# A GRU and a transformer block on eight cores: order of the first loads, of the second half of x, and of the side work in the recurrence

## The chip, the cores and the metric

The kernel runs on the 8 cores of one Trainium2 chip. Each core works on 8 of the 64 sequences and doesn't talk to the others. The metric is the device time in microseconds of the slowest core, as the median of several executions. A profiled execution gives one trace for each core.

## What is computed

The input x is 64 sequences x 64 steps x 512. First a GRU runs over each sequence, its output is added to x, and then comes a transformer block conditioned on a vector, whose output is added too:

```python
def cell(h, x):
    gi = x @ W_ih + b_ih
    gh = h @ W_hh + b_hh
    i_r, i_z, i_n = jnp.split(gi, 3, axis=-1)
    h_r, h_z, h_n = jnp.split(gh, 3, axis=-1)
    r = jax.nn.sigmoid(i_r + h_r)
    z = jax.nn.sigmoid(i_z + h_z)
    n = jnp.tanh(i_n + r * h_n)
    return (1.0 - z) * n + z * h
...
x = x + gru(cond, x)                       # 64 steps, one after another
ada = timestep_embed @ ada_w + ada_b       # shift, scale, gate, twice
x1 = _ln(x) * (1.0 + scale1) + shift1      # then attention over 16 heads
...                                        # then layer norm, two ffn products, gelu
```

All arrays are float32.

## The kernel before, in words

Each core holds its x as xT (128 partitions x 4 chunks of k x 64 steps x 8 sequences, 1 MB). A product with a large weight is done in three terms: both factors are split in a high part (a cast to fp32r, made by ScalarE) and a low part (the rest, made by a subtraction on another engine), and TensorE does high x high, high x w_lo and x_lo x high, four products of 256 columns each. Weights come in pieces of 128 x 512 (256 KB) into six raw slots, `raw`; a "conv" step casts a piece to w_hi (ScalarE, L661) and subtracts it to w_lo (VectorE, L834), which frees the raw slot; 16 slots hold the results.

**Before the recurrence.** SyncE issues all loads from one queue (L485 to L530): the first 32 steps of x in two chunks of 256 KB, the pieces of W_ih (12, `in_wih`) with the small bias columns between them, the recurrence weights `whh` in four chunks of 768 KB, then the second 32 steps of x in one load, then more bias columns, and then the pieces of later units. The load of piece n waits until piece n - 6 has been converted. Meanwhile TensorE does WARM = 4 products of constants (L1016), then the twelve units ("G", 0, c) of the input product of the first 32 steps (L935, twelve groups of the three terms). ScalarE does, in this order, the casts of the two chunks of x, four conversions, and then in turn the copy of unit c out of its bank to gi (L668) and the conversion of piece c + 4. There are three banks, so unit c waits for the copy of unit c - 3.

**The recurrence.** Each of the 64 steps does 32 products with `whh` in two halves (x2 = 0 and 1), in the trace as 64 records (L1033), each half followed by a chain: VectorE transposes the gates (L789, L790), ScalarE does the sigmoid (L637) and 1 - z (L640), VectorE a scan (L797), ScalarE the tanh (L643), VectorE the new state h (L813). GpSimd adds h to x (L564). Every fourth step VectorE seeds the bank of the next four steps with gi and a bias (L779, L780).

What each engine does beside the steps is made by `plan()`: a list for each step with halves ("part") of units: the G units of the second 32 steps of x (`late`, 24 halves), the A units of the conditioning (`ada`, 12 halves, L953, taken out by VectorE at L845 and L850), from step 43 on first units of attention, and at 48 places the stages of three layer norms (centring on VectorE is L457). `in_turn` is the order of the halves, one for each free step from step 1 on. Conversions of further pieces stand at the odd steps from FIRST_CONV = 5 on, where a slot is free. Every engine runs through the same list in its own program, in order.

The second half of x is cast by ScalarE behind step 0 (L650, two operations of 128 x 512) and its low part is made by GpSimd behind step 0 (L571, two operations). It goes into the same x_hi and x_lo that held the first half.

After step 63 come the rest of attention and the two ffn products; they are the same in both kernels.

## Time and profile before

| | us |
|---|---|
| median of 3 runs | 565.19 (565.15 to 565.25) |
| profiled execution | 565.63 |
| its span, slowest core (7) | 563.8 |
| spans of the cores | 562.2 to 563.8 |

| engine | busy us | share of the span |
|---|---|---|
| TensorE (PE) | 543.9 | 96% |
| VectorE (DVE) | 320.1 | 57% |
| ScalarE (ACT) | 254.4 | 45% |
| GpSimd (POOL) | 61.0 | 11% |

The span is from the first to the last instruction of a core; the execution's own time is 1.8 us longer. A busy share is an average over stages with different limits, so what a change in one stage is worth is read from that stage: from the order in time of the engines there, and from the wait that ends last.

### The profile page before, as it was taken

The page shows a single profiled execution, that of the slowest core. Times are in us where ns is not written, and L with a number is a line of the kernel's source. Part 1 is how long each engine was busy: PE and PEld are TensorE (multiplying, and loading weights), DVE is VectorE, ACT ScalarE, POOL GpSimd, SP SyncE. Part 2 cuts the span into 40 slices and gives each one's busy share as a digit, 9 for nine tenths or more (in the row PEclk, how much of TensorE's full clock was granted, in tenths as well). Part 3 has the DMA queues.
Part 4 walks back from the last instruction along what each step waited for, and adds up shares of the span by engine and source line. Part 5 has one row for each costly group of instructions (what it writes and reads, how often), then busy time and mean ns, then how long its engine had stood idle before and what let it go on. Part 6 is the DMA issues. An engine that isn't in the chain of part 4 may idle for free.

```text
span 563.8 us, 17483 instructions; the slowest of 8 cores (562.2 to 563.8 us)
## 1 busy us (share of the span) xinstructions
PE 543.9 (96%) x7124; PEld 477.5 (85%) x7124; DVE 320.1 (57%) x1003; ACT 254.4 (45%) x837; POOL 61.0 (11%) x125
## 2 busy tenths in 40 slices
PE   5989999999988999999999999999999999999997
PEld 4978888888877888888998888888888999998886
DVE  5345666666676656665344667237426687674224
ACT  4535555555554444554451823423443247665110
POOL 1020000110001001100000000000000663000041
PEclk8899999999999999999999999999999999999999
DMA  6870332111234200000051335332331202260002
GB/s 179 222 241 2 115 80 75 40 42 40 70 103 133 78 3 2 3 3 3 1 151 63 111 110 151 84 85 76 94 95 38 76 3 76 76 184 3 1 0 75
DMA packets 23184, 42.09 MB, mean 75 GB/s; under 512 B 3520, under 2 KB 4800, under 8 KB 23104
## 3 DMA queue, kind: packets, MB, share of 16 engines
q1 hardware_dynamic: 23104, 40.97, 25.2%
q8 instruction: 56, 0.92, 0.7%
q14 instruction: 24, 0.20, 0.1%
HBM read 39.92 MB, written 1.05 MB: 73 GB/s over the span
## 4 chain that ended last, share of the span: by engine, by line
PE 62%; DVE 2%; ACT 1%; issue 1%; POOL 0%; DVEq 0%; ACTq 0%; POOLq 0%
PE ps_u L935 46%; PE ps_gates_odd L1033 6%; PE ps_gates_even L1033 4%; PE ps_gates_odd L1095 2%; PE ps_gates_even L1066 1%; PE ps_ln L1118 1%; PE ps_gates_even L1076 1%; PE ps_ln L1125 0%; DVE normed_lo L476 0%; DVE ln_centered L469 0%; PE ps_gates_odd L1118 0%; ACT w_hi L661 0%; PE ps_gates_odd L1125 0%; ACT ln_centered L740 0%; DVE ps_u L882 0%
## 5 line engine op out<-in xcount | busy, mean ns | idle before, releaser
L834 DVE TENSOR_TENSOR w_lo<-raw,w_hi 128x512 fp32r<-128x512 f32 x108 | 74.3, 697 | 61.7 <-ACT w_hi L661 60.5
L1033 PE MATMUL ps_gates_even<-whh,h 128*32 128x192 f32 x2048 | 90.8, 329 | 6.0 <-DVE h L813 4.7
L1033 PE MATMUL ps_gates_odd<-whh,h 128*32 128x192 f32 x2048 | 90.8, 329 | 1.5 <-DVE h L813 1.5
L1033 PEld LDWEIGHTS ps_gates_even<-whh,h 128*32 128x32 f32 x2048 | 77.4, 138 | 14.2 <-DVE h L813 6.0
L1033 PEld LDWEIGHTS ps_gates_odd<-whh,h 128*32 128x32 f32 x2048 | 77.3, 138 | 8.7 <-DVE h L813 3.1
L637 ACT ACTIVATE rz<-rz_turned 128x32 f32<-128x32 f32 x128 | 30.5, 238 | 106.0 <-DVE rz_turned L789 99.5
L661 ACT CAST w_hi<-raw 128x512 fp32r<-128x512 f32 x108 | 64.5, 616 | 1.6 <-PE ps_u L935 1.3
L935 PE MATMUL ps_u<-normed_hi,w_hi 128*128 128x256 f32 (+1 forms) x288 | 59.5, 328 | 0.7 <-DVE normed_lo L476 0.5
L935 PE MATMUL ps_u<-normed_hi,w_lo 128*128 128x256 f32 (+1 forms) x288 | 59.1, 322 | 0.0
L935 PE MATMUL ps_u<-normed_lo,w_hi 128*128 128x256 f32 (+1 forms) x288 | 56.5, 318 | 0.0
L935 PEld LDWEIGHTS ps_u<-normed_hi,w_lo 128*128 128x128 f32 x288 | 44.9, 189 | 6.4 <-issue 2.5
L935 PEld LDWEIGHTS ps_u<-normed_hi,w_hi 128*128 128x128 f32 x288 | 43.6, 189 | 7.5 <-issue 3.2
L935 PEld LDWEIGHTS ps_u<-normed_lo,w_hi 128*128 128x128 f32 x288 | 44.4, 189 | 3.8
L564 POOL TENSOR_TENSOR residual<-xT,h 128x32 f32<-128x32 f32 x64 | 19.6, 307 | 231.8 <-DVE h L813 231.8
L935 PE MATMUL ps_u<-at_hi,w_hi 128*128 128x256 f32 (+1 forms) x180 | 38.6, 336 | 0.8 <-ACT at_hi L691 0.8
L935 PE MATMUL ps_u<-at_hi,w_lo 128*128 128x256 f32 (+1 forms) x180 | 37.4, 329 | 0.0
L935 PE MATMUL ps_u<-at_lo,w_hi 128*128 128x256 f32 (+1 forms) x180 | 37.4, 329 | 0.0
L789 DVE STREAM_TRANSPOSE rz_turned<-ps_gates_odd 128x128 f32<-128x128 f32 x64 | 20.3, 317 | 29.5 <-PE ps_gates_odd L1033 27.6
L797 DVE TENSOR_TENSOR_SCAN an<-rz,hn_in 128x32 f32<-128x32 f32 x128 | 29.8, 233 | 11.7
L813 DVE TENSOR_TENSOR_SCAN h<-omz,n_zh 128x32 f32<-128x32 f32 x128 | 26.1, 204 | 13.8 <-ACT n_zh L643 13.6
L789 DVE STREAM_TRANSPOSE rz_turned<-ps_gates_even 128x128 f32<-128x128 f32 x64 | 20.2, 316 | 24.0 <-PE ps_gates_even L1033 22.5
L935 PEld LDWEIGHTS ps_u<-at_hi,w_hi 128*128 128x128 f32 x180 | 28.0, 188 | 4.4 <-ACT at_hi L691 1.0
(135 smaller groups left out, 761.5 us busy)
## 6 DMA issues: line engine op xcount, KB each, us to landing
raw<-in_w SPq DMA_DIRECT2D x32, 256.0 KB, 2.7
raw<-in_ada SPq DMA_DIRECT2D x24, 256.0 KB, 3.4
raw<-in_wq SPq DMA_DIRECT2D x16, 256.0 KB, 2.8
raw<-in_wk SPq DMA_DIRECT2D x16, 256.0 KB, 3.0
raw<-in_wv SPq DMA_DIRECT2D x16, 256.0 KB, 2.8
raw<-in_wo SPq DMA_DIRECT2D x16, 256.0 KB, 3.0
raw<-in_wih SPq DMA_DIRECT2D x12, 256.0 KB, 4.8
whh<-in_whh SPq DMA_DIRECT2D x4, 768.0 KB, 11.5
```

The costliest lines, as they stand in the source:

```text
L564: nc.gpsimd.tensor_tensor(by_half(xr[:, :, :, s]), by_half(xT[:, :, s, :]), h_now(s + 1), ALU.add).then_inc(s_xr, 1)
L637: nc.scalar.activation(rz[x2][:, :, :, :, 1], gates, ACT.Sigmoid).then_inc(s_rz[x2], 1)
L661: nc.scalar.copy(piece(w)[0][:], src[:]).then_inc(s_w_hi, 1)
L789: nc.vector.transpose(turned[x2][:], rows[:, 0:4]).then_inc(s_turned[x2], 1)
L797: nc.vector.tensor_tensor_scan(flat(an[x2][:]), flat(rz[x2][:, 0]), flat(hn_in[x2][:, rows_of(s)]), 0.0, ALU.mult, ALU.add).then_inc(s_an[ ...
L813: nc.vector.tensor_tensor_scan(flat(h[(s + 1) % ROWS][:, x2, rows_of(s + 1)]), flat(omz[x2][:]), flat(n_zh[x2][:]), 0.0, ALU.mult, ALU.add ...
L834: nc.vector.tensor_tensor(piece(w)[1][:], src[:], piece(w)[0][:].bitcast(F32), ALU.subtract).then_inc(s_w_lo, 1)
L935: last = nc.tensor.matmul(to, a, b, start=(n == 0 and k == 0), stop=(n == 2 and k == KC - 1))
L1033: last = nc.tensor.matmul(ps_gates[s // ROWS % 2][j * QUARTER:(j + 1) * QUARTER, x2], h[s % ROWS][:, k // 2, :, k % 2, 1], whh[:, k, j, x2 ...
L1066: last = nc.tensor.matmul(ps_s[e * T:(e + 1) * T, col:col + T], qT[q % 2][:, 2 * c + e, b * T:(b + 1) * T], kT[q % 2][:, 2 * c + e, b * T: ...
L1076: last = nc.tensor.transpose(ps_pt[:, k * P:(k + 1) * P], soft[n % 2][:, k * P:(k + 1) * P], ident[:])
L1095: last = nc.tensor.matmul(ps_pv[s][half * T:(half + 1) * T, to], v_sb[q % 2][keys, 2 * m + i, d:d + T], pT[n % 2][keys, col:col + T], star ...
```

## The change

Five things are changed.

- SyncE loads x in two whole chunks (512 KB each, all 64 steps) with one weight piece behind each, and three of the four loads of `whh` stand between pairs of weight pieces; the fourth stands behind the last piece.
- The cast of the second chunk of x (first 32 steps) stands behind the first weight conversion on ScalarE, its subtraction likewise on VectorE.
- WARM is 7.
- The second half of x is cast by ScalarE in two parts, behind steps 0 and 1, and the low parts are made by VectorE behind steps 1 and 2 in place of GpSimd. The first A unit moves to steps 1 and 2, and the late G units begin at step 3.
- Conversions beside the recurrence start at step 4 and may stand at any step but those with s % 4 == 2 and those in which VectorE has work of a layer norm.

```diff
-WARM = 4
+WARM = 7
...
-FIRST_CONV = 5
+FIRST_CONV = 4
...
-    in_turn = late[:5] + ada[0:2] + late[5:9] + ada[2:4] + late[9:] + ada[4:]
+    in_turn = ada[0:2] + late[:8] + ada[2:4] + late[8:] + ada[4:]
...
+    dve_norm = {SLOT * (slot + 1) + PACE[stage] for slot in range(T // SLOT - 1) for stage in ("center", "scale", "norm", "shift", "low")}
+    conv_steps = [s for s in range(FIRST_CONV, T) if s % ROWS != 2 and s not in dve_norm]
...
-        if s >= FIRST_CONV and s % 2 and todo and (todo[0] < W_SLOTS or last_use[todo[0] - W_SLOTS] in ended):
+        if s in conv_steps and todo and (todo[0] < W_SLOTS or last_use[todo[0] - W_SLOTS] in ended):
...
             for n in range(2):
-                sp.dma_start(xT[:, 2 * n:2 * n + 2, 0:EARLY], x[:, 2 * n:2 * n + 2, 0:EARLY]).then_inc(s_x[n], 16)
-            for ld in loads[:3]:
+                sp.dma_start(xT[:, 2 * n:2 * n + 2], x[:, 2 * n:2 * n + 2]).then_inc(s_x[n], 16)
+                load(loads[n])
+            for ld in loads[2:4]:
                 load(ld)
...
-            for ld in loads[3:3 * KC]:
+            for ld in loads[4:RAW_SLOTS]:
                 load(ld)
-            for k in range(KC):
+            for k in range(3):
                 sp.dma_start(whh[:, k], whh_d[:, k]).then_inc(s_whh[k], 16)
-            sp.dma_start(xT[:, :, EARLY:], x[:, :, EARLY:]).then_inc(s_x[2], 16)
+                for ld in loads[RAW_SLOTS + 2 * k:RAW_SLOTS + 2 * k + 2]:
+                    load(ld)
+            sp.dma_start(whh[:, 3], whh_d[:, 3]).then_inc(s_whh[3], 16)
...
-                    if s == 0:
-
-                        x_flat = xT[:].rearrange("p c t b -> p c (t b)")
-                        for n in range(2):
-                            two = slice(2 * n, 2 * n + 2)
-                            pool.wait_ge(s_x_hi, n + 3)
-                            nc.gpsimd.tensor_tensor(x_lo[:, two], x_flat[:, two, EARLY * SEQ:], x_hi[:, two].bitcast(F32), ALU.subtract)\
-                                .then_inc(s_x_lo, 1)
...
-                    if s == 0:
-
-                        act.wait_ge(s_x[2], 16)
-                        for n in range(2):
-                            nc.scalar.copy(x_hi[:, 2 * n:2 * n + 2], x_flat[:, 2 * n:2 * n + 2, EARLY * SEQ:]).then_inc(s_x_hi, 1)
+                    if s < 2:
+                        if s == 0:
+                            act.wait_ge(s_unit, done(("G", 0, 3 * KC - 1)))
+                        nc.scalar.copy(x_hi[:, 2 * s:2 * s + 2], x_flat[:, 2 * s:2 * s + 2, EARLY * SEQ:]).then_inc(s_x_hi, 1)
...
+                    if w == 0:
+                        early_x(1)
...
+                    if 0 < s < 3:
+
+                        n = s - 1
+                        two = slice(2 * n, 2 * n + 2)
+                        dve.wait_ge(s_x_hi, n + 3)
+                        nc.vector.tensor_tensor(x_lo[:, two], x_flat[:, two, EARLY * SEQ:], x_hi[:, two].bitcast(F32), ALU.subtract)\
+                            .then_inc(s_x_lo, 1)
                     if s % ROWS == 2 and s + 2 < T:
                         seed(s // ROWS + 1)
...
-                last = nc.tensor.matmul(ps_gates[n // 2][:, n % 2], mean_of[:], ones[:], start=True, stop=True)
+                last = nc.tensor.matmul(ps_gates[n // 2 % 2][:, n % 2], mean_of[:], ones[:], start=True, stop=True)
```

`early_x(n)` holds, on ScalarE, the wait for chunk n of x and its cast, and on VectorE the wait for that cast and the subtraction, as the loops before had them.

Three places show how the order of the instructions moves. The first is SyncE's queue from its start. Before:

```order
L507 DMA xT<-in_x 128x2x256 x2
L504 DMA raw<-in_wih 128x512 x3
L511 DMA b_ih_cols<-in_b_ih 128x12
L511 DMA b_hh_cols<-in_b_hh 128x12
L512 DMA condT<-in_cond 128x32
L504 DMA raw<-in_wih 128x512 x9
L516 DMA whh<-in_whh 128x1536 x4
L517 DMA xT<-in_x 128x4x256
```

and now, where a row of x is twice as long:

```order
L509 DMA xT<-in_x 128x1024
L506 DMA raw<-in_wih 128x512
L509 DMA xT<-in_x 128x1024
L506 DMA raw<-in_wih 128x512 x3
...
L506 DMA raw<-in_wih 128x512 x2
L519 DMA whh<-in_whh 128x1536
L506 DMA raw<-in_wih 128x512 x2
L519 DMA whh<-in_whh 128x1536
L506 DMA raw<-in_wih 128x512 x2
L519 DMA whh<-in_whh 128x1536
L506 DMA raw<-in_wih 128x512 x2
L522 DMA whh<-in_whh 128x1536
```

The last two weight pieces stood behind loads of x and of weight pieces alone, and now stand behind three loads of `whh` as well; the load of the second half of x has gone into the first two.

The second is VectorE behind step 2 of the recurrence, from the last state of the step to the first operations of step 3. Before:

```order
L813 SCALAR_TENSOR_TENSOR h<-omz,n_zh 128x32
L779 STREAM_TRANSPOSE ps_gates_odd<-gi 128x2x128
L780 STREAM_TRANSPOSE ps_gates_odd<-hn_bias 128x2x64
L789 STREAM_TRANSPOSE rz_turned<-ps_gates_even 128x128
L790 STREAM_TRANSPOSE hn_in<-ps_gates_even 128x2x32
```

and now:

```order
L815 SCALAR_TENSOR_TENSOR h<-omz,n_zh 128x32
L835 TENSOR_TENSOR xT_lo<-xT,xT_hi 128x512
L781 STREAM_TRANSPOSE ps_gates_odd<-gi 128x2x128
L782 STREAM_TRANSPOSE ps_gates_odd<-hn_bias 128x2x64
L855 STREAM_TRANSPOSE ada_turned<-ps_u 128x128
L860 SCALAR_TENSOR_TENSOR adaT<-ada_turned,ada_b_cols 128x32
L791 STREAM_TRANSPOSE rz_turned<-ps_gates_even 128x128
L792 STREAM_TRANSPOSE hn_in<-ps_gates_even 128x2x32
```

The subtraction of x stands ahead of the seeds and the two operations of the first A unit behind them. (The scans L797 and L813 carry another name in the order than in the profile.)

The third is VectorE behind step 33, from the last state of the step to the transposes of step 34. Before:

```order
L813 SCALAR_TENSOR_TENSOR h<-omz,n_zh 128x32
L834 TENSOR_TENSOR w_lo<-raw,w_hi 128x512
L845 STREAM_TRANSPOSE ada_turned<-ps_u 128x128
L850 SCALAR_TENSOR_TENSOR adaT<-ada_turned,ada_b_cols 128x32
L457 TENSOR_TENSOR ln_centered<-residual,ln_mean 128x512
L789 STREAM_TRANSPOSE rz_turned<-ps_gates_even 128x128
```

and now:

```order
L815 SCALAR_TENSOR_TENSOR h<-omz,n_zh 128x32
L855 STREAM_TRANSPOSE ada_turned<-ps_u 128x128
L860 SCALAR_TENSOR_TENSOR adaT<-ada_turned,ada_b_cols 128x32
L459 TENSOR_TENSOR ln_centered<-residual,ln_mean 128x512
L791 STREAM_TRANSPOSE rz_turned<-ps_gates_even 128x128
```

The conversion has gone from this step.

## Rows read from the trace of the kernel before

**Rows 1.** Cores: span and mean granted clock of TensorE, core 7

```profile
core 7: 563.8 us, clock 0.992
```

**Rows 2.** Timeline of TensorE, core 7, before the recurrence: start, us, what, idle before

```profile
3.87 1.49 PE L1016 MATMUL ps_gates_odd<-ones,mean_of 128*128 128x192 f32 x4
9.78 1.19 PE L935 MATMUL ps_u<-xT_hi,w_hi 128*128 128x256 f32 x4 [4.42 <-ACT w_hi L661]
...
12.64 1.05 PE L935 MATMUL ps_u<-xT_hi,w_hi 128*128 128x256 f32 x4
...
17.05 0.64 PE L935 MATMUL ps_u<-xT_hi,w_hi 128*128 128x256 f32 x4
...
29.95 0.64 PE L935 MATMUL ps_u<-xT_lo,w_hi 128*128 128x256 f32 x4
31.85 2.84 PE L1033 MATMUL ps_gates_even<-whh,h 128*32 128x192 f32 x64 [1.25 <-DVE ps_gates_even L780]
```

**Rows 3.** Windows, core 7: length, busy us of PE, PEld, DVE, ACT, POOL, granted clock, DMA share, GB/s

```profile
0.00:8.00 8.00, 2.93 (x8) 2.42 (x8) 3.24 (x8) 2.10 (x3) 1.36 (x10) 1.00 0.61 142
8.00:12.00 4.00, 2.22 (x9) 2.16 (x10) 2.87 (x11) 3.09 (x5) 0.78 (x1) 0.66 0.82 258
12.00:20.00 8.00, 8.00 (x53) 8.00 (x53) 3.33 (x6) 3.93 (x8) 0.00 (x0) 0.74 0.73 174
20.00:28.00 8.00, 8.00 (x66) 8.00 (x65) 3.15 (x5) 4.80 (x10) 0.00 (x0) 0.90 1.03 256
28.00:34.00 6.00, 4.75 (x73) 4.43 (x76) 0.88 (x3) 1.34 (x5) 0.00 (x0) 0.97 1.02 330
```

**Rows 4.** DMA issues, core 7, 2.55 to 3.05 and 19.2 to 19.7: us to landing

```profile
raw<-in_wih SPq DMA_DIRECT2D x2, 256.0 KB, 7.6
...
whh<-in_whh SPq DMA_DIRECT2D x1, 768.0 KB, 14.1
```

**Rows 5.** Timeline of TensorE, core 4, second half of step 0

```profile
31.96 1.54 PE L1033 MATMUL ps_gates_even<-whh,h 128*32 128x192 f32 x32 [0.53 <-DMA whh<-in_whh]
```

**Rows 6.** Timeline of ScalarE, core 7: three casts, one copy of a G unit

```profile
9.06 1.93 ACT L661 CAST w_hi<-raw 128x512 fp32r<-128x512 f32 x3
...
12.88 0.47 ACT L668 ACTIVATE gi<-ps_u,gi_bias 128x256 f32<-128x256 f32 x1 [1.04 <-PE ps_u L935]
```

**Rows 7.** Timeline of TensorE, core 7: steps 1 to 3, and 33 to 35

```profile
35.36 2.84 PE L1033 MATMUL ps_gates_even<-whh,h 128*32 128x192 f32 x64 [0.68 <-DVE h L813]
...
39.77 2.84 PE L1033 MATMUL ps_gates_even<-whh,h 128*32 128x192 f32 x64 [0.67 <-DVE h L813]
...
43.44 2.84 PE L1033 MATMUL ps_gates_even<-whh,h 128*32 128x192 f32 x64
...
153.70 2.84 PE L1033 MATMUL ps_gates_even<-whh,h 128*32 128x192 f32 x64
...
157.21 2.84 PE L1033 MATMUL ps_gates_even<-whh,h 128*32 128x192 f32 x64 [0.24 <-DVE h L813]
...
161.50 2.84 PE L1033 MATMUL ps_gates_even<-whh,h 128*32 128x192 f32 x64 [1.01 <-DVE h L813]
```

**Rows 8.** Timeline of VectorE, core 7: scan of step 1, before step 3, behind step 33

```profile
37.91 1.27 DVE L797 TENSOR_TENSOR_SCAN an<-rz,hn_in 128x32 f32<-128x32 f32 x1
...
44.29 0.28 DVE L780 STREAM_TRANSPOSE ps_gates_odd<-hn_bias 128x128 f32<-128x128 f32 x1
45.37 0.32 DVE L789 STREAM_TRANSPOSE rz_turned<-ps_gates_even 128x128 f32<-128x128 f32 x1 [0.80 <-PE ps_gates_even L1033]
...
158.35 0.69 DVE L834 TENSOR_TENSOR w_lo<-raw,w_hi 128x512 fp32r<-128x512 f32 x1 [0.39 <-ACT w_hi L661]
158.96 0.31 DVE L845 STREAM_TRANSPOSE ada_turned<-ps_u 128x128 f32<-128x128 f32 x1
...
159.47 0.69 DVE L457 TENSOR_TENSOR ln_centered<-residual,ln_mean 128x512 f32<-128x512 f32 x1
```

**Rows 9.** Timeline of GpSimd, core 7, behind step 0

```profile
36.54 2.56 POOL L571 TENSOR_TENSOR xT_lo<-xT,xT_hi 128x512 fp32r<-128x512 f32 x2
```

More of the change, by code:

```diff
@@ L321, in build @@
         s_const, s_cols, s_cond = sem("s_const"), sem("s_cols"), sem("s_cond")
-        s_x = [sem(f"s_x_{n}") for n in ("early0", "early1", "late")]
+        s_x = [sem(f"s_x_{n}") for n in ("first", "second")]
         s_h0 = sem("s_h0")
@@ L558, in _ @@
                         pool.wait_ge(s_x[1], 16)
-                    if s == EARLY:
-                        pool.wait_ge(s_x[2], 16)
                     for x2 in range(2):
@@ L614, in _, with early_x @@
             x_flat = xT[:].rearrange("p c t b -> p c (t b)")
-            for n in range(2):
+            def early_x(n):
                 act.wait_ge(s_x[n], 16)
                 nc.scalar.copy(x_hi[:, 2 * n:2 * n + 2], x_flat[:, 2 * n:2 * n + 2, 0:EARLY * SEQ]).then_inc(s_x_hi, 1)
+            early_x(0)
             def input_part(x2, s):
@@ L645, in _ @@
                             input_part(x2, s + 1)
-                    if s == 0:
-                        act.wait_ge(s_x[2], 16)
-                        for n in range(2):
-                            nc.scalar.copy(x_hi[:, 2 * n:2 * n + 2], x_flat[:, 2 * n:2 * n + 2, EARLY * SEQ:]).then_inc(s_x_hi, 1)
+                    if s < 2:
+                        if s == 0:
+                            act.wait_ge(s_unit, done(("G", 0, 3 * KC - 1)))
+                        nc.scalar.copy(x_hi[:, 2 * s:2 * s + 2], x_flat[:, 2 * s:2 * s + 2, EARLY * SEQ:]).then_inc(s_x_hi, 1)
                     if s == T - 1:
@@ L760, in _, with early_x @@
             x_flat = xT[:].rearrange("p c t b -> p c (t b)")
-            for n in range(2):
+            def early_x(n):
                 two = slice(2 * n, 2 * n + 2)
@@ L764, in _ @@
                 nc.vector.tensor_tensor(x_lo[:, two], x_flat[:, two, 0:EARLY * SEQ], x_hi[:, two].bitcast(F32), ALU.subtract).then_inc(s_x_lo, 1)
+            early_x(0)
             halves = lambda t: t[:].rearrange("p (x g c) -> p x g c", x=2, g=3)
@@ L835, in _ @@
                     if w == 0:
+                        early_x(1)
                         dve.wait_ge(s_cols, 32)
```

## The prediction

> **What bounds the kernel now.** Read the cores first. The slowest core, number 7, ends at 563.8 us with a mean granted clock of 0.992 [rows 1], and the profiled execution took 565.63 us, 1.8 us more than its span and 0.44 us above the median of 565.19. I work on core 7 and carry differences over to the median.
>
> Second, TensorE in order of time [rows 2]. The four warm-up products of core 7 run until 5.36 us (3.87 + 1.49), then the engine idles 4.42 us for the first weight piece. From 9.78 us it does the twelve early G units: 36 groups of four products. The groups begin at half pace (1.05 us busy each), at 17.05 us they are at 0.64 us, and the group that starts at 17.05 is the tenth, the one at 29.95 the last: 26 groups in 12.90 us, 0.50 us apart (0.475 without the stretch near 24 us where the clock was granted below full). The recurrence starts at 31.85 us, 1.90 us after the start of the last group: its own 0.64 us and 1.25 us for the copy of gi and the seeds.
>
> Third, the windows of the transfers [rows 3]. Core 7 moved 1.14 MB until 8 us, 2.17 until 12, only 1.39 MB more until 20 (the queue stood still because the raw slots wait for conversions), and from 20 us on it is saturated: DMA share above 1, 256 GB/s at first and 330 later, 288 on average until 34 us.
>
> Fourth, when transfers land [rows 4]. The third weight piece, issued near 2.7 us, landed 7.6 us later. The last recurrence weight, issued near 19.3 us, took 14.1 us and landed near 33.4: core 7 needed it at about that time, after the first 32 records of step 0. Core 4 really stood 0.53 us for it [rows 5]. So the start is bound by TensorE, with the transfers right behind it.
>
> Fifth, the recurrence step by step [rows 7]. A step with half a G unit beside it takes 3.67 us (39.77 to 43.44) and TensorE sets it; a step with half an A unit takes 3.51 us (153.70 to 157.21), and then the chain through VectorE and ScalarE sets it. Step 1 took 4.41 us (35.36 to 39.77) and the step from 157.21 took 4.29.
>
> **The change, part by part.**
>
> *Later first product.* SP now issues 512 KB of x, a weight piece, and 512 KB of x. The first product needs both casts of x. Ahead of the end of the second chunk stand 1.31 MB in the queue, exactly what stood ahead of the end of the third weight piece before (2 x 0.26 + 3 x 0.26), so I let it land when that one did: 10.3 us [rows 4]. With a cast of about 0.6 us (three take 1.93 us in a row [rows 6]) the first product starts at 10.9 us instead of 9.78: **+1.15 us**. With the same number of slow groups, the eleventh unit, whose first group started about 27.5 us (29.95 less five groups), would start at 28.6.
>
> *Weights behind recurrence weights.* Pieces 10 and 11 now stand behind 1.05 MB of x and three of the four 0.79 MB recurrence chunks: 6.32 MB of the queue end with piece 10, where before it was about 3.4 MB. What is the delay between a place in the queue and landing? The last recurrence chunk stood at 6.85 MB and landed near 33.4 us, when core 7 had moved 3.56 + 13.4 x 0.288 = 7.42 MB: 0.57 MB. So piece 10 lands when 6.89 MB are moved. The order now keeps the queue full, since behind each waiting piece a large chunk is already in flight; so from 12 us I take the saturated 288 GB/s: 12 + (6.89 - 2.17) / 0.288 = 28.4 us. ScalarE takes its queue in order: cast of piece 10, and only then the copy of G unit 7 out of its bank (0.47 us [rows 6]), for which G unit 10 waits because there are three banks. So unit 10 starts at 28.4 + 1.1 = 29.5 us, not 28.6, and the recurrence at 29.5 + 5 x 0.475 + 1.90 = 33.8 us: **+1.95 us** against 31.85, the 1.15 within it. The bounds are the two rates of core 7 itself [rows 3]. At 330 GB/s piece 10 lands at 26.3 us and gates nothing: +1.15. At 256 it lands at 30.4: +3.95. I take the middle because it is the mean over a long saturated stretch. The last recurrence chunk (7.37 + 0.57 MB) lands at 32.0 us: no wait there.
>
> *Three more warm-up products.* 0.36 us each (3.87 to 5.36 for four): they end at 6.45 us. TensorE then idles until 10.9: 4.45 us, as long as the 4.42 us after which core 7 ran at half pace [rows 2]. I take nothing for it; what it could give is a rival below.
>
> *Second half of x.* Before, ScalarE cast it after step 0 and GpSimd subtracted it in two operations (2.56 us from 36.54 [rows 9]). Beside them VectorE's scan at 37.91 took 1.27 us [rows 8] where it otherwise takes 0.23, and step 1 took 4.41 us instead of 3.67. Without GpSimd on it that goes: **-0.74 us**. What comes instead is VectorE's own: 0.69 us after step 1 and after step 2. After step 1 it fits (a gap of more than 1 us). After step 2 the queue of VectorE now holds the subtraction, the seeds of the next rows and the two operations of the first A unit, which moved from steps 6 and 7 to 1 and 2. Before, 0.80 us of idle were left behind the seeds [rows 8], 0.16 less beside an A unit (3.67 - 3.51). New work is 0.61 for the subtraction (158.35 to 158.96) and 0.51 for A (158.96 to 159.47): 1.12 - 0.64 = 0.48 us late, step 3 takes 3.99 us instead of 3.67: **+0.32 us**. The same numbers of G and A halves stand in steps 1 to 7, so their order costs nothing else. Bounds: 0 if the seeds overlap, +0.64 if both subtractions hurt.
>
> The Trainium skill has a rule for that scan ("SBUF — State Buffer", section "Who interferes with whom"): VectorE and GpSimd share one port pair, and who comes second is blocked for the whole instruction. By that rule the 1.27 us is GpSimd's instruction and not VectorE's load, so all of it goes; the trace agrees as far as one scan shows it.
>
> *Conversions elsewhere.* They now begin at step 4, keep off steps with seeds or with VectorE's layer norm work, and so step 33 loses its own. There VectorE did w_lo, two operations of A and the centring in a row from 158.35 [rows 8], the next transposes came late and TensorE stood 1.01 us [rows 7]. Without w_lo's 0.61 and the cast of 0.6 ahead of it, the step goes from 4.29 to 3.51 us: **-0.78 us** (bounds 0 and -0.78). Conversions beside A units at steps 11 and 12 could cost up to 0.1 each; I take 0. What converts in the G steps hides behind TensorE's 3.67 us.
>
> **Sum.** +1.95 - 0.74 + 0.32 - 0.78 = +0.75 us. 565.63 + 0.75 = 566.4 for a profiled execution, and 565.19 + 0.75 = **565.9 us** for the median. Case one, with its bounds: 565.1 to 567.2.
>
> **The rivals.**
>
> *Two: a slower share of the transfers* (slower than before). Place: the cast of piece 10 on ScalarE, with the copies of units 7 and 8 behind it. At 256 GB/s for the slowest core the sum is +2.75: 567.9 us. For it: core 7 had just that rate from 20 to 28 us, and now all eight cores draw without a pause earlier. It decides (over 0.2%) from about +1.13 us, where piece 10 lands after 28.8 us, a rate under 281 GB/s. Against: others drew more later.
>
> *Three: the inputs come in time and only the late start is left.* At 330 GB/s: +1.15 - 1.20 = -0.05, 565.1 us.
>
> *Four: the clock stays up* (faster). The warm-up now ends at 6.45, and core 7's granted clock was full in the windows before 8 us and fell afterwards. If it held, the nine slow groups, which took 17.05 - 9.78 = 7.27 us, would take 4.28 and give back 3.0 us. With transfers at 330 GB/s the recurrence would then start at 26.3 + 1.1 + 2.4 + 1.90 = 31.7 us: -0.15 - 1.20 = -1.35, **563.8 us**. Without the faster transfers piece 10 gates anyway, and case one is back. Against it speaks that the idle time stays as long as it was; that the change does not do what it says of TensorE is thus what I expect.
>
> The Trainium skill ("TensorE: Matmul & The Clock Gate", "What's actually happening") says that the low clock is the default and activity releases it; by that rule three more products could be enough on some cores, and the result would be case four's 563.8 us where transfers allow it. The idle rows say no for core 7.
>
> **How the numbers follow.** Case one 0.50, two 0.15, three 0.15, four 0.20. A measurement can tell about 0.2%, 1.13 us, from no change: the borders are 564.06 and 566.32. Four gives faster 0.19; of case one about a third lies above 566.3, which with two makes slower 0.32; the rest, 0.49, is within. The range takes case four's value as lower end and leaves out most of case two: 563.8 to 567.5.
>
> **What would show it.** In the new trace of the slowest core: first G product near 10.9 us; an idle gap of TensorE of about 1 us before unit 10 put down to ScalarE or a transfer of in_wih; the recurrence starting near 33.8; step 1 at 3.5; the scan of step 1 at 0.23 us; step 3 near 4.0; the step after 33 at 3.5. Wrong if pieces 10 and 11 land before 27 us, or if the G groups run at full pace from the first.

## The result, and the profile after

The changed kernel takes 566.96 us, the median of its runs, where the kernel before took 565.75 in the same session. The ratio is 1.0024, with an interval of 1.0015 to 1.0032: slower by 0.24%, some 1.4 us. That lies inside the range on record (563.8 to 567.5) and 1.1 us above the number (565.9). It is just beyond the 0.2% within which "same" had the largest chance, so the case that came is the one called slower, which had 0.32; the interval reaches to both sides of that border. The number 565.9 was reckoned from the 565.19 us of the first runs. In the session of the result the kernel before was at 565.75, so about half of the 1.1 us is the base and half the change itself. In some executions the cores of one die show a lower granted clock and take some per cent longer: they are counted in the medians, and left out of the ratios, the intervals and the figures by core.

The profiled execution took 568.14 us, 1.2 above the median, so its slowest core shows more harm than the usual execution has. The spans of the slowest core and of the middle of each die:

```profile
core 6: 566.3 us, clock 0.994
...
die 0 (median of its cores): 563.3 us, clock 0.993
die 1 (median of its cores): 563.0 us, clock 0.995
```

Core 6 stands 3 us behind the middle of its die. In the kernel before the slowest core stood at 563.8 us [rows 1], and its other seven at 562.2 to 563.4. So there are two things to explain: what all cores lost, and what one core lost on top.

TensorE of core 6 before and in the first steps of the recurrence (start, us, what, idle before), to be laid beside [rows 2] and the first part of [rows 7]:

```profile
6.43 0.85 PE L1026 MATMUL ps_gates_odd<-ones,mean_of 128*128 128x192 f32 x2
10.65 1.03 PE L945 MATMUL ps_u<-xT_hi,w_hi 128*128 128x256 f32 x4 [3.38 <-ACT xT_hi L613]
...
14.82 0.74 PE L945 MATMUL ps_u<-xT_hi,w_lo 128*128 128x256 f32 x4 [0.58 <-DVE w_lo L843]
...
25.06 0.74 PE L945 MATMUL ps_u<-xT_hi,w_hi 128*128 128x256 f32 x4 [0.47 <-ACT gi L667]
...
30.02 0.74 PE L945 MATMUL ps_u<-xT_hi,w_hi 128*128 128x256 f32 x4 [1.85 <-ACT gi L667]
30.59 0.63 PE L945 MATMUL ps_u<-xT_hi,w_lo 128*128 128x256 f32 x4
31.07 0.84 PE L945 MATMUL ps_u<-xT_lo,w_hi 128*128 128x256 f32 x4
...
33.41 1.05 PE L945 MATMUL ps_u<-xT_lo,w_hi 128*128 128x256 f32 x4
35.72 2.84 PE L1043 MATMUL ps_gates_even<-whh,h 128*32 128x192 f32 x64 [1.25 <-DVE ps_gates_even L782]
39.23 2.84 PE L1043 MATMUL ps_gates_even<-whh,h 128*32 128x192 f32 x64 [0.68 <-DVE h L815]
...
42.74 2.84 PE L1043 MATMUL ps_gates_even<-whh,h 128*32 128x192 f32 x64 [0.24 <-DVE h L815]
...
46.25 2.84 PE L1043 MATMUL ps_gates_even<-whh,h 128*32 128x192 f32 x64 [0.24 <-DVE h L815]
```

The warm-up now runs until 7.28 us (6.43 + 0.85). The first product starts at 10.65. Six groups before the end, at 30.02, the eleventh unit (unit 10) starts after 1.85 us of idle time that ends with ScalarE's copy of gi. Then something happens that [rows 2] has nothing of: after two groups at full pace the rest run at half pace again, 1.05 us busy each. The recurrence starts at 35.72 us, where core 7 before started at 31.85.

ScalarE of the same core shows who made TensorE wait:

```profile
24.01 0.62 ACT L658 CAST w_hi<-raw 128x512 fp32r<-128x512 f32 x1 [3.18 <-DMA raw<-in_wih]
24.54 0.47 ACT L667 ACTIVATE gi<-ps_u,gi_bias 128x256 f32<-128x256 f32 x1
...
28.97 0.62 ACT L658 CAST w_hi<-raw 128x512 fp32r<-128x512 f32 x1 [3.08 <-DMA raw<-in_wih]
29.50 0.47 ACT L667 ACTIVATE gi<-ps_u,gi_bias 128x256 f32<-128x256 f32 x1
```

The second pair is the predicted chain: the cast of piece 10 waits 3.08 us for its transfer, and the copy of unit 7, whose products had long been done, stands behind it in ScalarE's queue. The first pair is the same pattern one recurrence chunk earlier, at pieces 8 and 9; it costs TensorE the 0.47 us at 25.06.

The windows of core 6 (length, busy us of PE, PEld, DVE, ACT, POOL, granted clock, DMA share, GB/s), as in [rows 3]:

```profile
0.00:8.00 8.00, 4.85 (x14) 4.34 (x14) 3.12 (x8) 2.71 (x4) 1.37 (x10) 1.00 0.65 164
8.00:12.00 4.00, 1.35 (x7) 1.38 (x8) 1.73 (x7) 1.25 (x4) 0.00 (x0) 0.85 0.93 261
12.00:20.00 8.00, 7.42 (x54) 7.13 (x54) 4.23 (x10) 5.16 (x10) 0.81 (x1) 0.86 0.90 267
20.00:28.00 8.00, 7.53 (x63) 7.28 (x61) 2.02 (x3) 2.36 (x5) 0.00 (x0) 1.00 0.98 285
28.00:34.00 6.00, 4.15 (x25) 3.98 (x24) 1.38 (x2) 2.72 (x6) 0.00 (x0) 0.78 0.96 331
31.00:35.00 4.00, 3.46 (x18) 3.17 (x17) 0.20 (x1) 1.16 (x3) 0.00 (x0) 0.57 0.90 334
```

The transfers do run without the stop that the kernel before had between 12 and 20 us (267 GB/s instead of 174). From 31 to 35 us the mean granted clock is 0.57: the clock went from its upper level (2.4 GHz) to its lower (1.2 GHz) right behind the idle time.

VectorE of core 6 in steps 1 and 2, the rows that answer to [rows 8]:

```profile
41.78 0.23 DVE L799 TENSOR_TENSOR_SCAN an<-rz,hn_in 128x32 f32<-128x32 f32 x1
...
43.56 0.67 DVE L835 TENSOR_TENSOR xT_lo<-xT,xT_hi 128x512 fp32r<-128x512 f32 x1
44.67 0.32 DVE L791 STREAM_TRANSPOSE rz_turned<-ps_gates_even 128x128 f32<-128x128 f32 x1 [0.44 <-PE ps_gates_even L1043]
...
46.91 0.67 DVE L835 TENSOR_TENSOR xT_lo<-xT,xT_hi 128x512 fp32r<-128x512 f32 x1
47.50 0.45 DVE L781 STREAM_TRANSPOSE ps_gates_odd<-gi 128x256 f32<-128x256 f32 x1
...
48.53 0.31 DVE L791 STREAM_TRANSPOSE rz_turned<-ps_gates_even 128x128 f32<-128x128 f32 x1
```

The scan of step 1 takes 0.23 us where it took 1.27, and step 1 takes 3.51 us (39.23 to 42.74) where it took 4.41. The first subtraction ends 0.44 us before VectorE is needed. Step 3 takes 3.79 us on core 0 (43.47 to 47.26). Later, around step 34, the same core 6 (rows as in [rows 7]):

```profile
160.42 2.84 PE L1043 MATMUL ps_gates_even<-whh,h 128*32 128x192 f32 x64 [0.24 <-DVE h L815]
...
163.93 1.37 PE L1043 MATMUL ps_gates_even<-whh,h 128*32 128x192 f32 x28 [0.24 <-DVE h L815]
```

The step behind 33 takes 3.51 us (160.42 to 163.93) instead of 4.29.

**Where it went.** What lies behind the recurrence's start can be read as span less start. On the slowest cores it is 563.8 - 31.85 = 531.95 us before and 566.3 - 35.72 = 530.58 now, so 1.4 us were won in the steps. The start itself differs from core to core. Sorted, the eight cores' starts before are 29.18, 29.73, 29.90, 29.97, 30.10, 30.42, 30.77 and 31.85 us, and now 30.93, 31.02, 31.21, 31.75, 32.71, 32.94, 33.48 and 35.72. The middle moved from 30.04 to 32.23, by 2.2 us; the last by 3.9. Less the 1.4 won, the last of this execution loses 2.5 us (566.3 - 563.8). The other cores won more behind their start: step 0 took 3.51 us on all cores now, and before 3.82 to 4.28 on six of the eight (3.51 on core 7). So the middle core of this pair of profiles loses only 0.4 us (spans of 562.8 and 563.2). The time is that of the last.

**The profile of before was itself an unusual one.** In it the granted clock stood at 0.81 for a stretch on every core: some 15 us on cores 0 to 3, from 21 or 22 us on, and 5 us on cores 4 to 7. None of the other twelve profiles of this case has that. A window of core 7, and on core 0 the whole of step 0 and the first half of step 1:

```profile
24.00:25.00 1.00, 1.00 (x10) 1.00 (x10) 0.65 (x1) 0.59 (x2) 0.00 (x0) 0.81 0.87 227
```

```profile
30.42 3.39 PE L1033 MATMUL ps_gates_even<-whh,h 128*32 128x192 f32 x64 [1.25 <-DVE ps_gates_even L780]
34.48 1.80 PE L1033 MATMUL ps_gates_even<-whh,h 128*32 128x192 f32 x32 [0.68 <-DVE h L813]
```

The groups stand 0.53 us apart in that stretch instead of 0.475, which makes the starts before some 0.5 to 0.8 us late (an estimate from these two figures and the length of the stretch), and the 64 records of step 0 are busy for 3.39 us on core 0 instead of 2.84. A second profile with the same instructions up to step 3, that of e8 below, has no such stretch: its starts are 28.84 to 30.07 us with the middle at 29.50. Against that one the middle of the changed kernel moved by 2.7 us.

### The profile page after: what moved, and what is told of

Same layout as the page of the kernel before. It is cut to its first block, busy times and chain, and to the rows that moved or that the text cites. A ratio compares the mean times of both kernels' runs of the same rounds, so it can differ in the third digit from the quotient of the medians.

```text
span 566.3 us, 17494 instructions; the slowest of 8 cores (561.9 to 566.3 us)
## 1 busy us (share of the span) xinstructions
PE 545.9 (96%) x7130; PEld 479.0 (85%) x7130; DVE 320.9 (57%) x1005; ACT 254.0 (45%) x837; POOL 60.2 (11%) x123
## 3 DMA queue, kind: packets, MB, share of 16 engines
HBM read 39.92 MB, written 1.05 MB: 72 GB/s over the span
## 4 chain that ended last, share of the span: by engine, by line
PE 62%; DVE 2%; ACT 1%; issue 1%; POOL 0%; DVEq 0%; ACTq 0%; POOLq 0%
PE ps_u L945 46%; PE ps_gates_odd L1043 6%; PE ps_gates_even L1043 4%; PE ps_gates_odd L1105 2%; PE ps_gates_even L1076 1%; PE ps_ln L1128 1%; PE ps_gates_even L1086 1%; PE ps_ln L1135 0%; DVE normed_lo L478 0%; DVE ln_centered L471 0%; PE ps_gates_odd L1128 0%; ACT w_hi L658 0%; PE ps_gates_odd L1135 0%; ACT ln_centered L739 0%; DVE ps_u L892 0%
## 5 line engine op out<-in xcount | busy, mean ns | idle before, releaser
L567 POOL TENSOR_TENSOR residual<-xT,h 128x32 f32<-128x32 f32 x64 | 21.2, 332 | 231.7 <-DVE h L815 231.7
L799 DVE TENSOR_TENSOR_SCAN an<-rz,hn_in 128x32 f32<-128x32 f32 x128 | 28.8, 225 | 13.0 <-ACT rz L635 1.7
## 6 DMA issues: line engine op xcount, KB each, us to landing
whh<-in_whh SPq DMA_DIRECT2D x4, 768.0 KB, 10.5
```

The costliest lines, as they stand in the source:

```text
L567: nc.gpsimd.tensor_tensor(by_half(xr[:, :, :, s]), by_half(xT[:, :, s, :]), h_now(s + 1), ALU.add).then_inc(s_xr, 1)
L799: nc.vector.tensor_tensor_scan(flat(an[x2][:]), flat(rz[x2][:, 0]), flat(hn_in[x2][:, rows_of(s)]), 0.0, ALU.mult, ALU.add).then_inc(s_an[ ...
```

## The experiments

Every run lists the spans of all eight cores. The median over all cores and executions of a kernel says what the usual core does; the median of the slowest core is what the time follows. I use both, since the rare late core hides small effects:

| kernel | median us | ratio to before [interval] | usual core, us | slowest core, us |
|---|---|---|---|---|
| before, in the three sessions of experiments | 566.06, 566.02, 565.38 | | 562.7, 562.6, 562.4 | 564.2, 564.2, 563.6 |
| changed kernel | 566.96 | 1.0024 [1.0015, 1.0032] | 563.4 | 565.0 |
| e1 two pieces first | 565.08 | 0.9987 [0.9975, 0.9999] | 562.2 | 563.2 |
| e2 x in halves | 567.42 | 1.0022 [1.0009, 1.0035] | 563.1 | 565.4 |
| e3 warm-up 4 | 567.56 | 1.0023 [1.0010, 1.0036] | 563.4 | 565.3 |
| e4 old conversion steps | 568.09 | 1.0034 [1.0020, 1.0048] | 564.0 | 566.3 |
| e5 old loads, new steps | 564.52 | 0.9976 [0.9965, 0.9986] | 561.3 | 562.7 |
| e6 halves, pieces first | 564.13 | 0.9967 [0.9954, 0.9980] | 561.4 | 562.4 |
| e7 low part on GpSimd | 567.88 | 1.0026 [1.0011, 1.0042] | 564.3 | 565.8 |
| e8 new conversion steps alone | 565.31 | 0.9985 [0.9971, 0.9999] | 561.7 | 563.4 |
| e9 = e6, warm-up 20 | 564.46 | 0.9984 [0.9973, 0.9994] | 561.3 | 562.7 |
| e10 = e6, warm-up 4 | 564.00 | 0.9973 [0.9963, 0.9983] | 561.4 | 562.2 |
| e11 two chunks between, alone | 564.65 | 0.9986 [0.9978, 0.9995] | 561.6 | 562.8 |

My theory: the last two weight pieces, now behind three recurrence chunks, come late and hold ScalarE, and with it TensorE (below: piece 10 gates, or the gate). The rivals: the whole loads of x are what costs; or the warm-up and the clock; or the new work in the steps.

**e1: the last two pieces ahead of the third chunk** of whh, nothing else changed.

```diff
-            for k in range(3):
+            for k in range(2):
                 sp.dma_start(whh[:, k], whh_d[:, k]).then_inc(s_whh[k], 16)
                 for ld in loads[RAW_SLOTS + 2 * k:RAW_SLOTS + 2 * k + 2]:
                     load(ld)
-            sp.dma_start(whh[:, 3], whh_d[:, 3]).then_inc(s_whh[3], 16)
+            for ld in loads[RAW_SLOTS + 4:3 * KC]:
+                load(ld)
+            for k in range(2, KC):
+                sp.dma_start(whh[:, k], whh_d[:, k]).then_inc(s_whh[k], 16)
```

> The changed kernel with one difference: the last two pieces of W_ih are loaded ahead of the third chunk of the recurrence weights, no longer behind it. Theory one (place in the queue): in the changed kernel piece 10 lands late, ScalarE stands for it and TensorE stands before the eleventh unit (0.28 to 1.85 us on seven cores, 1.85 on the slowest, where the clock then fell). Those idle times go, ScalarE no longer waits 3 us for a transfer before piece 10, the recurrence starts about 0.8 to 1 us earlier on the slowest core, and the median is about 1 us under the changed kernel's 566.96, near that of the kernel before. Rival (only the later first product counts): the idle time before the eleventh unit moves elsewhere, time within 0.3 us of the changed kernel's.

It takes 565.08 us. Against the changed kernel that is 0.9987 / 1.0024, 0.37% or 2.1 us less; the usual core gains 1.2 and the slowest 1.8. TensorE of its slowest core, number 2, has no idle time left before the eleventh unit, and no wait for whh (the first product and the recurrence's start):

```profile
11.43 1.19 PE L948 MATMUL ps_u<-xT_hi,w_hi 128*128 128x256 f32 x4 [4.80 <-ACT xT_hi L616]
...
32.41 0.89 PE L1046 MATMUL ps_gates_even<-whh,h 128*32 128x192 f32 x16 [1.25 <-DVE ps_gates_even L785]
```

No other idle of over 0.25 us lies between these two rows. What is left of the loss sits at the first of them: a core that gets x at 11.4 us starts the recurrence at 32.4. The eight starts lie between 28.96 and 32.41 us. The place is settled: it is the place of the last two pieces behind the third chunk. The gain was larger than the 1 us or so that theory one gave.

**e2: x in halves again**, the second half behind the last chunk as before. The chunks stay interleaved.

```diff
-                sp.dma_start(xT[:, 2 * n:2 * n + 2], x[:, 2 * n:2 * n + 2]).then_inc(s_x[n], 16)
+                sp.dma_start(xT[:, 2 * n:2 * n + 2, 0:EARLY], x[:, 2 * n:2 * n + 2, 0:EARLY]).then_inc(s_x[n], 16)
...
             sp.dma_start(whh[:, 3], whh_d[:, 3]).then_inc(s_whh[3], 16)
+            sp.dma_start(xT[:, :, EARLY:], x[:, :, EARLY:]).then_inc(s_x[2], 16)
```

> The changed kernel with one difference: x is loaded in halves as in the kernel before (two chunks of 256 KB for the first 32 steps, the second half behind the last recurrence chunk). Theory one: the first product is back near 8.8 to 9.8 us on all cores (changed: 8.9 to 11.1), every weight piece stands 0.52 MB earlier in the queue, 0.52 / 0.288 = 1.8 us, so hardly a wait before the eleventh unit is left; together 1.5 to 2 us off the changed kernel's 566.96: near 565.2. Rival (the interleaved recurrence chunks alone do the harm): the idle time before the eleventh unit stays, and under 0.5 us is won.

This missed: 567.42 us, no better than the changed kernel. Products start earlier on most cores (7.3 to 10.5 us), but the gate stands. TensorE of core 6, the slowest, and behind it ScalarE:

```profile
29.07 0.74 PE L949 MATMUL ps_u<-xT_hi,w_hi 128*128 128x256 f32 x4 [1.34 <-ACT gi L671]
...
33.43 0.89 PE L1047 MATMUL ps_gates_even<-whh,h 128*32 128x192 f32 x15 [1.25 <-DVE ps_gates_even L786]
```

```profile
28.03 0.62 ACT L662 CAST w_hi<-raw 128x512 fp32r<-128x512 f32 x1 [2.56 <-DMA raw<-in_wih]
28.55 0.47 ACT L671 ACTIVATE gi<-ps_u,gi_bias 128x256 f32<-128x256 f32 x1
```

With half a megabyte less ahead of it, piece 10 still lands at 28.03, only 0.9 us earlier, and what TensorE wins at the start it idles away in front of unit 10. The first product and the gate do not add up: where the gate stands, it sets the start. In this profile that is so on five of the eight cores (idle times of 0.40 to 1.49 us before unit 10); the other three have none, and the usual core gains 0.3 us.

**e6: both edits of e1 and e2 together**, to see what x costs once the gate is gone.

> Both edits of the runs before at once: x in halves and pieces 10 and 11 ahead of the third recurrence chunk, with two recurrence chunks still between the pieces. Theory one: first product at 8.5 to 10.5 us, no idle time over 0.7 us among the units, the recurrence from 28.5 to 31.5 us; 0.5 to 1 us under the 565.08 us of the run with two pieces first. Rival (the slowest core is set by the clock and not by the start of the first product): within 0.3 us of 565.1.

564.13 us, 0.33% faster than before. The usual core is at 561.4, 0.8 us better than e1: that is what the whole loads of x cost when nothing else gates (six executions of e6, in another session than e1; by the ratios it is 0.20%, 1.1 us). The starts lie at 27.74 to 31.56 us.

**e5: the whole load order of before**, with the changed kernel's steps and engines. It leaves only what was done to the steps.

> The changed kernel with the whole load order of the kernel before (x in halves, twelve weight pieces, then the recurrence weights, then the second half of x); the steps of the recurrence stay as changed. Theory one (the loads cost, the steps win): no idle time before the eleventh unit, the recurrence starts near 31.9 us at worst as in the kernel before, and the steps give back 0.9 + 0.2 + 0.8 less 0.15 us for step 3: 1.2 us faster than the kernel before, 564.5 to 564.9 against its 565.8 to 566.1. Rival (the second half of x, landing near 34 us, is now waited for in steps 0 and 1): the gain is eaten, within 0.3 us of the kernel before.

564.52 us, 0.9976 of before: -1.36 us, and the usual core -1.3, where -1.2 stood on record for the steps (-0.74, +0.32, -0.78). So the steps won what was predicted. (The text on record for this run lists 0.9 + 0.2 + 0.8 less 0.15, which adds up to 1.75 and not to its 1.2; what is missing there is what other steps give back, see the next section.) The loads lost all of it and more: from 0.9976 to 1.0024 are 0.48%, 2.7 us for the time, 2.1 for the usual core. The profile also shows that here, as in the kernel before, the last chunk of whh comes late, on four cores. TensorE of core 2, the slowest:

```profile
30.92 1.68 PE L1043 MATMUL ps_gates_even<-whh,h 128*32 128x192 f32 x32 [1.25 <-DVE ps_gates_even L782]
34.05 1.54 PE L1043 MATMUL ps_gates_even<-whh,h 128*32 128x192 f32 x32 [1.45 <-DMA whh<-in_whh]
```

**e8: the new conversion steps alone**, put into the kernel before.

```diff
-FIRST_CONV = 5
+FIRST_CONV = 4
...
+    conv_steps = [s for s in range(FIRST_CONV, T) if s % ROWS != 2 and s not in dve_norm]
...
-        if s >= FIRST_CONV and s % 2 and todo and ...
+        if s in conv_steps and todo and ...
```

> The kernel before with one part of the change: the conversions beside the recurrence from step 4 on, away from seeds and from VectorE's layer norm work. Theory one: step 34 takes 3.5 us instead of 4.29, all else as before: 0.7 to 0.8 us faster than the kernel before (ratio 0.9987). Rival: the time comes back behind it, no difference within 0.2 us.

565.31 us, 0.9985: -0.85 us; the usual core -0.9. Step 34 takes 3.52 us on core 0:

```profile
156.89 2.84 PE L1035 MATMUL ps_gates_even<-whh,h 128*32 128x192 f32 x64 [0.24 <-DVE h L815]
160.41 2.84 PE L1035 MATMUL ps_gates_even<-whh,h 128*32 128x192 f32 x64 [0.24 <-DVE h L815]
```

Its start is that of the kernel before, and in it seven of eight cores stood for the last chunk of whh in step 0, by 0.36 to 1.28 us. Core 7 of it:

```profile
32.63 1.54 PE L1035 MATMUL ps_gates_even<-whh,h 128*32 128x192 f32 x32 [1.02 <-DMA whh<-in_whh]
```

The one profile of the kernel before had this wait on core 4, 0.53 us [rows 5]. There the low granted clock had made TensorE late on most cores. That this is why the wait is rarer there is likely, but not shown by two executions. The changed order has no such wait on any core, so interleaving chunks does remove a real wait; the prediction gave that no value.

**e4: the old conversion steps** in the changed kernel, the reverse of e8.

> The changed kernel with the conversions at the odd steps from 5 on, as in the kernel before. Theory one: step 34 takes 4.3 us again instead of 3.52, the rest as in the changed kernel: 0.8 us slower than 566.96, 567.7. Rival (the 0.77 us was made good elsewhere, by a slack behind it): no difference, within 0.3 us.

568.09 us: 0.10% above the changed kernel, 0.6 us, with intervals that overlap; the usual core, 564.0 against 563.4, says 0.6 too. The time alone would not settle it; the rows do. On all eight cores the long step is back. Core 0:

```profile
160.84 2.84 PE L1043 MATMUL ps_gates_even<-whh,h 128*32 128x192 f32 x64 [0.24 <-DVE h L815]
...
165.12 2.84 PE L1043 MATMUL ps_gates_even<-whh,h 128*32 128x192 f32 x64 [1.01 <-DVE h L815]
```

4.28 us from 160.84 to 165.12, and the idle 1.01 us of before.

**e7: the subtraction of the second half back on GpSimd**, with both casts behind step 0.

```diff
+                    if s == 0:
+                        for n in range(2):
+                            two = slice(2 * n, 2 * n + 2)
+                            pool.wait_ge(s_x_hi, n + 3)
+                            nc.gpsimd.tensor_tensor(x_lo[:, two], x_flat[:, two, EARLY * SEQ:], x_hi[:, two].bitcast(F32), ALU.subtract)\
+                                .then_inc(s_x_lo, 1)
...
-                        nc.vector.tensor_tensor(x_lo[:, two], x_flat[:, two, EARLY * SEQ:], x_hi[:, two].bitcast(F32), ALU.subtract)\
```

> The changed kernel with the second half of x treated as before: both casts behind step 0 on ScalarE, both subtractions behind step 0 on GpSimd, none on VectorE behind steps 1 and 2. Theory one: the scan of step 1 takes over 1 us again and step 1 goes from 3.51 us to 4.2 or 4.4, step 3 goes from 3.80 back to 3.67; together 0.6 to 0.8 us slower than the changed kernel (567.6 against 566.96). Rival (the step's length came from the late G unit beside it, not from GpSimd): step 1 stays at 3.5.

567.88 us. By the ratios (1.0026 against 1.0024) that is only 0.1 us above the changed kernel, where 0.6 to 0.8 stood on record; the usual core, 564.3, is 0.9 above. The time leaves the size open, and the rows show the mechanism. GpSimd, VectorE and TensorE of core 0, one fence each:

```profile
37.36 2.56 POOL L574 TENSOR_TENSOR xT_lo<-xT,xT_hi 128x512 fp32r<-128x512 f32 x2
```

```profile
38.73 1.28 DVE L807 TENSOR_TENSOR_SCAN an<-rz,hn_in 128x32 f32<-128x32 f32 x1
```

```profile
36.18 2.84 PE L1044 MATMUL ps_gates_even<-whh,h 128*32 128x192 f32 x64 [0.68 <-DVE h L823]
...
40.59 1.70 PE L1044 MATMUL ps_gates_even<-whh,h 128*32 128x192 f32 x36 [1.14 <-DVE h L823]
```

Two GpSimd operations take 2.56 us, so the second begins at about 38.64 (37.36 + 1.28) and ends at 39.92. The scan begins at 38.73 and ends at 40.01: it lasts as long as that one operation. Step 1 is back at 4.41 us, now with half an A unit beside it, so the length came from the scan alone. The Trainium skill ("SBUF — State Buffer", section "Who interferes with whom") says that of VectorE and GpSimd the one that comes second on their port pair is blocked for the whole instruction; by that rule the scan should take the 1.19 us that are left of GpSimd's operation and its own 0.23, together 1.42 us. The trace agrees in that the scan ends behind the operation, but only 0.09 us behind: it took 1.28 (the ends on GpSimd are rough).

**e3: warm-up of 4 products** in the changed kernel (`WARM = 7` to `WARM = 4`).

> The changed kernel with four warm-up products instead of seven. Theory one (they change nothing, since TensorE still idles 1.7 to 4.3 us before the first product and the clock falls): 566.96 within 0.4 us, and nine or so slow groups on each core as now. Rival (they help cores whose clock rose near 7 us): 0.5 to 1.5 us slower than the changed kernel.

567.56 us, and the usual core at 563.4 as with seven. TensorE idles 3.4 to 6.0 us before the first product here, and nothing changes in the time. In its profile core 4 met the clock drop after an idle of 1.75 us before unit 10, while cores 2 and 5 had idles of 2.19 and 2.31 us in the same place and kept the upper clock.

**e9 and e10: the version of e6 with 20 and with 4 warm-up products.**

> The version with x in halves and pieces 10 and 11 ahead of the third recurrence chunk, with twenty warm-up products instead of seven, so that TensorE is busy from 2.4 to about 8 us and idles under 2 us before the first product. Theory (the clock fell because of the idle time, and slow groups cost up to 3 us on the slowest core): most cores run the first groups at full pace, 0.64 us each instead of 1.05, and the recurrence starts 1 to 3 us earlier where no transfer is late: 562 to 563.5 us. Rival (the recurrence weights now set the start): the clock holds, but TensorE waits for the last recurrence chunk in step 0, and under 0.5 us is won against 564.13.

> The same version with four warm-up products. Theory (three more products change little, since the clock falls before or soon after the first product either way): within 0.4 us of 564.13. Rival (they help where no transfer gates): 0.5 to 1.5 us slower.

With 4 it is 564.00 us, the same as e6 as far as the intervals tell. With 20 the clock is up at the first product, and the time is 564.46, not better. Two rows of TensorE on core 5 and two on core 2 show what takes the gain:

```profile
11.16 0.81 PE L1033 MATMUL ps_gates_odd<-ones,mean_of 128*128 128x192 f32 x4
11.67 0.78 PE L952 MATMUL ps_u<-xT_hi,w_hi 128*128 128x256 f32 x4
```

```profile
13.45 0.75 PE L952 MATMUL ps_u<-xT_hi,w_lo 128*128 128x256 f32 x4 [0.75 <-DVE w_lo L850]
...
24.40 0.75 PE L952 MATMUL ps_u<-xT_hi,w_hi 128*128 128x256 f32 x4 [1.09 <-ACT gi L674]
```

On core 5 the warm-up itself is what the first product follows, at 11.67 us. So it is on all eight cores: the first products start at 10.5 to 11.7 us, where those of e10 start at 8.7 to 10.2. On core 2 TensorE is fast and then waits for weight pieces, 0.75 and 1.09 us; it starts the recurrence at 31.62. Core 1 has such a wait too (0.63 us), and the other six have none over 0.25 us: there it is the longer warm-up that spends what the full pace gives. A warm-up that holds the clock and ends when the first operands are there (between 7 and 20 products) was not tried, so what the clock is worth here stays open.

**e11: only two chunks of whh between the pieces**, in the kernel before (e1's order; the other two behind the last piece).

> The kernel before with one part alone: two chunks of the recurrence weights between weight pieces (behind pieces 5 and 7), the other two behind piece 11; x in halves as it was, steps as they were. In the run with only the conversion steps changed seven of eight cores waited 0.36 to 1.28 us in step 0 for the last recurrence chunk. Theory (the queue stood empty while the raw slots waited, and two chunks fill it): these waits go, no new one comes before the units, 0.4 to 0.8 us faster than the kernel before. Rival (the slowest core is one whose TensorE is late anyway and which does not wait): within 0.2 us of the kernel before.

564.65 us, 0.9986; the usual core gains 0.8. No core waits for whh, none idles before unit 10, and the starts are 28.4 to 30.9 us. So the idea of interleaving is right, and the changed kernel carried it one chunk too far. e6 and e10 are the fastest versions that ran: 0.27 to 0.33% under the kernel before. e11's change and the steps' should add up to about that (-0.14% and -0.24%), and nearly do.

## Why the prediction was right or wrong

- **Later first product (+1.15, to 10.9 us).** It starts at 10.65 us on core 6 and at 8.9 to 11.1 on the others. The place was right, and so was "the 1.15 within it": e2 shows that it adds nothing on the cores where piece 10 gates, e6 against e1 that it is worth 0.8 us once nothing gates.
- **Pieces 10 and 11 behind three chunks.** Shown by e1. The cast of piece 10 starts at 28.97 us on core 6 (on record: 28.4) and between 25.5 and 29.0 on seven cores. It waits 2.7 to 3.2 us for its transfer there. The windows of core 6 give 1.31 + 1.04 + 2.14 + 2.28 + 0.32 = 7.09 MB moved until 28.97, 0.77 behind the place of 6.32 MB in the queue, where 0.57 stood on record. The idle time before unit 10 was to be about 1 us and is 0.28 to 1.85; core 5 has none.
- **The start of the recurrence (+1.95, to 33.8 us).** This is the step that was mis-sized. The seven cores that kept their clock start at 30.93 to 33.48, and the middle of all eight moved by 2.2 us. But the slowest core started at 35.72, +3.9. The sum had the idle time and no term for the clock behind it: on core 6 the clock fell behind the 1.85 us, and between 31.07 and the end four groups ran slowly. At the pace of 0.475 us a group the recurrence would have started at 30.02 + 0.10 + 5 x 0.475 + 1.90 = 34.4 (the 0.10 for the longer first group): 0.6 us of the excess are the later landing, and 1.3 us the clock.
- **One core carried over to the median.** The sum of +0.75 us is nearly what the usual core lost (562.6 to 563.4, +0.8). That nearness is in part luck: the start moved by more than the 1.95 us of the sum (2.2 for the middle core, 2.7 against the profile of e8), and the wait for the last chunk, whose removal the sum lacks, paid some of it back. The time follows the slowest of eight, and that one spreads more now: 565 us or more in 10 of 19 executions of the changed kernel, up to 567.4, against 9 of 29, 6 of 23 and 0 of 24 in the three sets of the kernel before; in the session of the result itself, 10 of 19 executions took 566.8 us or more, against 1 of 17 of the kernel before. I put the rest of the 1.36 us down to this spread. Which core is last changes from one execution to the next, so it is no property of a core. That the clock drop makes the far end of the spread is shown in three profiles (core 6 here, core 4 of e3, core 0 of e4, which idled 2.28 us and started at 36.07), each of them the slowest core; for executions without a profile it is only argued.
- **Warm-up (0).** Right in the time: e3, e10. Its length was misread: the row from 3.87 to 5.36 is the second half of the four products (eight records in all, from 2.43 us on [rows 3]), so three more take 1.0 to 1.9 us and not 3 x 0.36. They end at 6.4 to 7.3 us, and the idle time behind them on core 6 is 3.38 us and not 4.45. The sum took nothing from it, so the number did not suffer.
- **Second half of x (-0.74).** Step 1 gained 0.90 us (4.41 to 3.51) rather than 0.74, because it had half an A unit beside it instead of half a G unit; step 2 accordingly 0.16. Steps 6, 7 and 13, which lost their A halves, give back 0.16, 0.07 and 0.17. Step 3 takes 3.79 us instead of the 3.99 on record: +0.13, not +0.32. What VectorE does ahead of the transposes of step 3 took 1.62 us from start to start (46.91 to 48.53) where the sum had 1.74 (0.62 for the seeds, 1.12 of new work), so the transposes came 0.35 us late and not 0.48. The signs and the mechanism were right, shown by the rows of e7.
- **Conversions elsewhere (-0.78).** Right on all cores: e8 and e4. The 64 steps together won 1.3 us on core 6 against core 7 before (from the start of step 0 to that of step 63), where the sum had 1.20.
- **The last chunk of whh.** "No wait there" held. But the prediction read the kernel before as bound by TensorE with the transfers close behind, from a profile with one short wait. In the e8 profile of the same loads the wait is on seven of eight cores, and its removal is a gain (e11: -0.8 us for the usual core) that is missing from the sum. The profile that was read was the one with the low granted clock, which probably hid part of it.
- **The rivals.** A slower share of the transfers (two) had the right place, and on core 6 its mark came, if narrowly: piece 10 is cast at 28.97 us, where the border on record was 28.8, and the 4.74 MB between 12 us and that moment make 279 GB/s, where it was 281. From 12 to 28 us core 6 moved 276 GB/s and the other seven 292 to 308. So the last core is last in part through its transfers (0.6 us) and more through the clock (1.3 us). The upper end of case one on record, 567.2, does not follow from its rates: 256 GB/s gives +2.75 and 567.9, as in case two. Inputs in time (three) is refuted by the waits. A clock that holds from the first product (four) did not come: on every core three to seven of the first groups take about 1.05 us, before as now.

## What to carry to other kernels

Put a large load between small ones only as far as nothing due soon stands behind it: write down for each load how many bytes end with it, add the backlog that landings show (here 0.6 to 0.8 MB), and compare with the time at which the consumer asks. Two of four chunks in between took away a wait and cost nothing; the third, put in front of the last two pieces, cost 2.1 us, more than the 1.4 us that the steps won. Where eight cores load at the same time, price a change for the usual core and for the late one apart, and look at several profiles before calling a wait absent. Look at the granted clock of the profile that you reckon from: a stretch below full pace makes TensorE late and can hide waits for transfers.

## What had not been expected of the hardware

The granted clock fell in the middle of dense work, on three cores of different profiles, each time behind an idle of 1.75 to 2.28 us in front of unit 10. On three other cores idles of 2.19, 2.22 (core 4 of e7) and 2.31 us in the same place did not do it. On core 6 the drop cost 1.3 us on top of the 1.85 us of idle time.

In the kernel before, the clock was granted at 0.81 in a stretch of busy products: on core 7 from about 24 to 29 us, with TensorE busy all the time (0.90 on average from 20 to 28 us [rows 3]). It came on all eight cores of that execution, between 21 and 24 us, and lasted some 15 us on the cores of one die and 5 us on those of the other. In no other profile here, that of the changed kernel included, does this value occur. I have not tried what decides it.

The cores do not get their data at the same time: in one execution piece 10 is cast at 25.5 us on one core and at 29.0 on another, with the same queue on each.
